# First tile of the causal stage prepared inside the dilated stage, and the first four expert blocks loaded on a partial landing count

**Trace summary.** The page is one execution under the profiler, slowest core; times in us unless marked ns, Lnnn a source line. Parts: engine busy times, 40 slices in busy tenths (PEclk is TensorE's granted clock), DMA queues, the critical chain, the costliest instruction groups (busy, mean ns, idle before and its releaser), DMA issues. The chain is left out here.

```text
span 1385.8 us, 33121 instructions
## 1 busy us (share of the span) xinstructions
PE 1311.8 (95%) x10531; PEld 1039.6 (75%) x10532; DVE 814.2 (59%) x1708; ACT 776.1 (56%) x3019; POOL 560.5 (40%) x678
## 2 busy tenths in 40 slices
PE   6999999999999869999999999998299999999997
PEld 5998888988889747777777777776166666667665
DVE  5645555445554557888898888886333433443443
ACT  6767677676676537777777777776022222222221
POOL 1556554544545122323444444445413333333333
PEclk9999999999999989999999999999589999999999
DMA  7143333433223253442333433335896555655655
GB/s 274 48 158 127 123 114 106 132 102 114 91 98 121 76 182 131 160 145 99 130 129 116 141 126 129 130 108 178 285 299 111 99 102 104 101 101 103 105 98 79
DMA packets 82636, 179.22 MB, mean 129 GB/s; under 512 B 11184, under 2 KB 12720, under 8 KB 81968
## 3 DMA queue, kind: packets, MB, share of 16 engines
q1 hardware_dynamic: 49760, 98.60, 21.2%
q0 software_dynamic: 23024, 60.86, 19.3%
q10 hardware_dynamic: 9808, 19.21, 5.0%
HBM read 93.93 MB, written 89.49 MB: 132 GB/s over the span
## 5 line engine op out<-in xcount | busy, mean ns | idle before, releaser
L1590 POOL DMA_INDIRECT out<-d_y,d_idx_out x71 | 110.7, 1559 | 253.7 <-DMA out<-d_y,d_idx_out 168.0
L1010 ACT ACTIVATE b_probs<-b_bank,b_neg_max 128x128 f32<-128x128 f32 x512 | 181.5, 399 | 31.2 <-DVE b_neg_max L1128 31.2
L255 ACT ACTIVATE a_probs<-a_bank,a_neg_max 128x64 f32<-128x64 f32 x512 | 152.7, 407 | 77.6 <-DVE a_neg_max L351 77.6
L1699 PE MATMUL d_bank<-halves,d_xg_T_hi 128*128 x568 | 186.1, 409 | 2.4 <-DVE d_xg_T_lo L1637 2.4
L429 PE MATMUL a_bank<-a_x_hi,wqkv_hi 128*128 128x256 f32 x512 | 146.6, 286 | 12.7 <-DVE wqkv_lo L303 10.2
L429 PE MATMUL a_bank<-a_x_hi,wqkv_lo 128*128 128x256 f32 x512 | 146.4, 286 | 0.0
L429 PE MATMUL a_bank<-a_x_lo,wqkv_hi 128*128 128x256 f32 x512 | 146.1, 285 | 0.0
L1641 DVE TENSOR_TENSOR d_hidden<-d_gate,d_bank 128x256 f32<-128x256 f32 x71 | 29.9, 421 | 189.5 <-ACT d_gate L1540 189.5
L898 POOL TENSOR_TENSOR b_rstd<-b_var,b_minus_half 128x1 f32<-128x1 f32 x64 | 35.8, 560 | 258.8 <-DVE b_var L1087 217.1
L255 ACT ACTIVATION_READ_ACCUMULATOR a_probs<-a_bank,a_neg_max 128x1 f32 x512 | 138.6, 301 | 0.0
L248 ACT ACTIVATE a_k_blk<-a_bank,a_bqk_sb 32x256 f32<-32x256 f32 x256 | 119.3, 466 | 33.4 <-PE a_bank L429 30.2
(11 more groups left out here) (205 smaller groups left out, 3451.1 us busy)
## 6 DMA issues: line engine op xcount, KB each, us to landing
r_xrows<-xs_dram ACTq DMA_DIRECT2D x67, 260.5 KB, 2.7
halves<-halves_dram SPq DMA_DIRECT2D x16, 1024.0 KB, 10.8
a_x_raw<-x_pairs SPq DMA_DIRECT2D x16, 512.0 KB, 4.1
weights_arena<-w POOLq DMA_DIRECT2D x32, 256.0 KB, 3.3
h_dram<-h_out SPq DMA_DIRECT2D x32, 256.0 KB, 2.0
h1b_dram<-h1b_out SPq DMA_DIRECT2D x32, 256.0 KB, 4.1
halves_dram<-chunk_hi POOLq DMA_DIRECT2D x32, 256.0 KB, 2.3
halves_dram<-chunk_lo POOLq DMA_DIRECT2D x32, 256.0 KB, 2.9
```

The source lines that it names most:

```text
L255: last = nc.scalar.activation(probs[a][:, h, :], bank[2 * a + i][:, (h % 8) * SEG:(h % 8 + 1) * SEG], ACT.Exp, bias=neg_max[a][:, h:h + 1] ...
L1010: last = nc.scalar.activation(probs[:, g, j, :], bank[g][:, j * P:(j + 1) * P], ACT.Exp, bias=neg_max[:, h:h + 1], accum_out=sums[:, h:h + 1])
L1590: pool.indirect_dma_start(out_dram, bass.IndirectOffsetOnAxis(idx_out[slot][:, 0:1], 0), y[par][:], None, compute_op=ALU.add).then_inc(add ...
L1699: last = nc.tensor.matmul(bank[2 + par][:], x[:, kt], w, start=n == 0, stop=n == 3 * KT - 1)
```

**Old kernel.**

| quantity | before |
|---|---|
| median of 3 runs | 1386.77 us (1386.61 to 1387.41) |
| profiled execution | 1387.3 us, span 1385.8 us |
| TensorE (PE) busy | 1311.8 us, 95% |
| VectorE (DVE) busy | 814.2 us, 59% |
| ScalarE (ACT) busy | 776.1 us, 56% |
| GpSimd (POOL) busy | 560.5 us, 40% |

**Reference program.**

```python
def _L0_tok_ref(x, Wqkv, b_qkv, Wout, b_out):          # dilated attention
    xs = x.reshape(B, -1, 128, D)[:, :, ::2, :]        # every second token: segments of 64
    q, k, v = split(einsum('bnld,ed->bnle', xs, Wqkv) + b_qkv)   # 16 heads of 32
    out = softmax(q @ k.T * scale) @ v
    return (out @ Wout.T + b_out).reshape(B, -1, D)
def _L0_attn_ref(x, Wq, bq, Wkv, bkv, Wo, bo):         # causal, 4 kv heads, rope
    q, k = apply_rope(x @ Wq + bq), apply_rope(k of (x @ Wkv + bkv))
    return softmax(causal(q @ k.T * scale)) @ v @ Wo + bo
def _L0_ffn_ref(x, router_w, w1, w2, w3):              # 8 experts, top 2
    topk_vals, topk_idx = top_k(x @ router_w.T, 2)
    expert_out = (silu(x @ w1[e]) * (x @ w2[e])) @ w3[e]
    return sum over the two chosen experts, weighted by softmax(topk_vals)
h = _L0_tok_ref(x, ...)
h = h + _L0_attn_ref(_layernorm(h), ...)
h = h + _L0_ffn_ref(_layernorm(h), ...)
```

**Patch.** The causal block's state for tile 0 (and all eight PSUM banks) is now made ahead of the dilated block. In the last pair of the dilated block h1 of tile 0 is loaded early, normalised, transposed, split, and projected on Wq and Wkv between the last pair's own steps; the causal block begins with tile 0's k bias and rotation, and does the split of Wo after iteration 0 instead of before it. The 16 KB-per-partition load of w3 is cut in eight, issued from tiles 9 to 15. The last dilated pair is written out by itself on TensorE and ScalarE and no longer the last turn of a loop.

In routing, GpSimd counts `rows_landed` up by one when all scatters through chunk 6 have landed (ahead of chunk 7's scatters), and again after the last. VectorE computes first a small table for blocks 0 to 3 alone (row offset, expert, and whether each block's 128 rows are all in chunks up to 6), then the full tables. Each of the four loads waits only for the count that its own rows need; TensorE starts on the small table. Pad rows are written two by SyncE and six by ScalarE (before: three and five). ScalarE's load of block 4 waits for the second count.

```diff
...
@@ -136,15 +138,17 @@
             load(2)
             store(0, 0)
             store(0, 1)
+            sp.wait_ge(h1_stored[0], 16)
+            sp.dma_start(next_h1, h1_dram[0:P, :]).then_inc(next_h1_in, 16)
             with sp.Fori(2, NPAIR - 1) as p:
                 load(p + 1)
                 store_b(p - 2, 0)
                 store_b(p - 2, 1)
                 store(p - 1, 0)
                 store(p - 1, 1)
-            for a in range(2):
-                sp.wait_ge(h1_stored[a], 16 * (NPAIR - 2))
-            sp.dma_start(next_h1, h1_dram[0:P, :]).then_inc(next_h1_in, 16)
+            sp.wait_ge(h1_stored[1], 16)
+            sp.wait_ge(tile0["xn1_done"], 1)
+            sp.dma_start(next_h1, h1_dram[P:2 * P, :]).then_inc(tile0["h1_in"], 16)
             for p in (NPAIR - 2, NPAIR - 1):
                 store_b(p - 1, 0)
                 store_b(p - 1, 1)
...
@@ -219,6 +223,10 @@
             with pool.Fori(6, NPAIR - 1) as p:
                 prepare(p, 2 * p, 2)
             prepare(NPAIR - 1, 2 * (NPAIR - 1), 1)
+            pool.wait_ge(tile0["zeroed"], 1)
+            pool.wait_ge(tile0["var1_done"], 1)
+            pool.sem_inc(pool_held, 1)
+            pool.tensor_tensor(tile0["rstd1"][:], tile0["var1"][:], tile0["minus_half"][:], ALU.pow).then_inc(tile0["rstd1_done"], 1)
             add_bo(NPAIR - 2)
             split_chunk(NTILE - 1, False)
             pool.wait_ge(chunk_stored, 2 * 16 * NTILE)
@@ -239,6 +247,9 @@
                         last = nc.scalar.activation(q_T[:, ft, :], bank[i][:, (ft % 2) * PAIR:(ft % 2 + 1) * PAIR],
                                                     ACT.Identity, bias=bqk_sb[:, ft:ft + 1], scale=SCALE)
                     last.then_inc(q_taken, 1)
+                if isinstance(p, int) and p == NPAIR - 1:
+                    act.wait_ge(tile0["xT_full"], 1)
+                    nc.scalar.copy(xT_hi[:].rearrange("p k t -> p (k t)"), bank[4][:]).then_inc(tile0["xT_hi_done"], 1)
                 for i in range(2):
                     act.wait_ge(qk_full, 4 * p + i + 3)
                     for ft in (2 * i, 2 * i + 1):
...
@@ -385,7 +397,19 @@
                 iteration(p, True, True)
 
             last = NPAIR - 1
-            scale_probs(last - 1, 0)
+            dve.wait_ge(next_h1_in, 16)
+            nc.vector.bn_stats(tile0["stats1"][:], next_h1).then_inc(tile0["stats1_done"], 1)
+            dve.wait_ge(tile0["stats1_done"], 1)
+            nc.vector.bn_aggr(tile0["mv1"][:], tile0["stats1"][:]).then_inc(tile0["mv1_done"], 1)
+            dve.wait_ge(tile0["mv1_done"], 1)
+            nc.vector.tensor_scalar_add(tile0["var1"][:], tile0["mv1"][:, 1:2], EPS).then_inc(tile0["var1_done"], 1)
+            scale_half(last - 1, 0, 0)
+            dve.wait_ge(tile0["rstd1_done"], 1)
+            nc.vector.tensor_scalar(tile0["xn1"][:], next_h1, tile0["mv1"][:, 0:1], tile0["rstd1"][:], ALU.subtract, ALU.mult).then_inc(tile0["xn1_done"], 1)
+            scale_half(last - 1, 0, 1)
+            dve.wait_ge(tile0["xT_hi_done"], 1)
+            nc.vector.tensor_tensor(xT_lo[:].rearrange("p k t -> p (k t)"), bank[4][:],
+                                    xT_hi[:].rearrange("p k t -> p (k t)").bitcast(F32), ALU.subtract).then_inc(tile0["xT_lo_done"], 1)
             take_probs_T(last - 1, 0)
             scale_probs(last - 1, 1)
             take_v(last, 0, True)
@@ -408,6 +432,9 @@
             nc.vector.tensor_tensor(y_lo[1][:].rearrange("p k t -> p (k t)"), bank[2][:],
                                     y_hi[1][:].rearrange("p k t -> p (k t)").bitcast(F32), ALU.subtract).then_inc(y_lo_done, 1)
             add_bo(last, 0)
+            dve.wait_ge(tile0["q_full"], 1)
+            dve.wait_ge(early_in, 16 * len(early_loads))
+            nc.vector.tensor_tensor(qk[:, 0:NH, :].rearrange("p h d -> p (h d)"), bank[4][:], bq_sb[:], ALU.add).then_inc(tile0["q_taken"], 1)
             take_out(last, 1, False)
             add_bo(last, 1)
 
@@ -429,6 +456,12 @@
                                 last = nc.tensor.matmul(dst, w[:, kt, e:e + P], x[:, kt, :], start=n == 0, stop=n == 3 * KT - 1)
                                 n += 1
                     last.then_inc(qk_full, 1)
+                    if i == 1 and isinstance(p, int) and p == NPAIR - 1:
+                        pe.wait_ge(tile0["xn1_done"], 1)
+                        pe.wait_ge(y_lo_done, 2 * p - 2)
+                        for kt in range(KT):
+                            t = nc.tensor.transpose(bank[4][:, kt * P:(kt + 1) * P], tile0["xn1"][:, kt * P:(kt + 1) * P], ident[:])
+                        t.then_inc(tile0["xT_full"], 1)
 
             def project_v(p, a, first):
                 if first:
...
@@ -514,8 +549,16 @@
             iteration(0, True, False)
             pe.wait_ge(early_in, 16 * len(early_loads))
             iteration(1, True, True, True)
-            with pe.Fori(2, NPAIR) as p:
+            with pe.Fori(2, NPAIR - 1) as p:
                 iteration(p, True, True)
+            iteration(NPAIR - 1, True, True)
+
+            def project_first(dst, w_hi, w_lo, products):
+
+                for n in products:
+                    x, w = ((xT_hi, w_hi), (xT_hi, w_lo), (xT_lo, w_hi))[n % 3]
+                    m = nc.tensor.matmul(dst, x[:, n // 3], w[:, n // 3], start=n == 0, stop=n == 3 * KT - 1)
...
@@ -528,10 +571,15 @@
             transpose_probs(last, 0, False)
             weigh_values(last, 0, bank[5], probs_T, pT_taken, 4 * last + 2)
             transpose_last(0)
+            pe.wait_ge(wb_split, 2)
+            project_first(bank[4][:], wq_hi, wq_lo, range(0, 4))
             project_out(last, 0, False)
             transpose_last(1)
+            project_first(bank[4][:], wq_hi, wq_lo, range(4, 7))
             weigh_values(last, 1, bank[2], last_probs_T, last_taken, 2)
+            project_first(bank[4][:], wq_hi, wq_lo, range(7, 12)).then_inc(tile0["q_full"], 1)
             project_out(last, 1, False)
+            project_first(bank[5][:, 0:PAIR], wkv_hi, wkv_lo, range(12)).then_inc(tile0["kv_full"], 1)
 
 
 def routing_state(nc, ctx, held):
...
@@ -753,7 +801,23 @@
                      halves_dram[half, e * KT:(e + 1) * KT].rearrange("k p n -> p k n")).then_inc(halves_in[e], 16)
 
 
-def causal_attention(nc, h1_dram, h1b_dram, h1, h1_stored, h1b_stored, h1b, wb_parts, small, h2_dram, xn_dram, logits, tables, w3_load, r, xs_dram, pads, halves, halves_dram, halves_in):
+def first_tile_state(nc, ctx):
+
...
@@ -836,12 +895,10 @@
             for a in range(2):
                 sp.wait_ge(h1_stored[a], 16 * NPAIR)
                 sp.wait_ge(h1b_stored[a], 16 * NPAIR)
-            load_h1(1)
+            load_h1(2)
             load_residual(0)
             for dst, src in tables:
                 sp.dma_start(dst, src).then_inc(tables_in, 16)
-            sp.dma_start(*w3_load).then_inc(consts_in, 16)
-            load_h1(2)
             load_h1(3)
 
             def iteration(t, more_h1):
@@ -867,6 +924,8 @@
             for t in range(9, 16):
                 iteration(t, True)
                 known_rows(t - 9)
+                for e in {9: (0, 1)}.get(t, (t - 8,)):
+                    sp.dma_start(w3_load[0][:, e], w3_load[1][:, e]).then_inc(consts_in, 16)
...
@@ -919,9 +975,11 @@
                 pool.tensor_copy(v[:], v_next[:]).then_inc(v_moved, 1)
 
             def iteration(i, new, mid, late, next_norm):
+                if known(i) and i == 0:
+                    rotate(i)
                 if next_norm:
                     rstd(i + 1, var1, rstd1, var1_done, rstd1_done)
-                if new:
+                if new and not (known(i) and i == 0):
                     rotate(i)
                 if mid:
                     spread_recip(i - 1)
@@ -930,7 +988,6 @@
                 if new:
                     move_v(i)
 
-            rstd(0, var1, rstd1, var1_done, rstd1_done)
             iteration(0, True, False, False, True)
             iteration(1, True, True, False, True)
             pool.wait_ge(tables_in, 16 * len(tables))
@@ -973,6 +1030,10 @@
                 known_scatter(t)
             rstd(NTILE - 1, var2, rstd2, var2_done, rstd2_done)
             expert_weights(pool, r, small["tok"], 7, ())
+            for j in range(4):
+                pool.wait_ge(r["scattered"][j], 32 * (6 if j == 0 else 7))
+                pool.sem_inc(pool_held, 1)
+            pool.sem_inc(r["rows_landed"], 1)
             for j in range(1, 4):
...
@@ -1164,11 +1222,13 @@
             def iteration(i, new, mid, late, routed, next_norm, ranked=None, weighed=None, first=None, second=None):
                 if ranked is not None:
                     take_ranks(nc, dve, r, bank[6][:, PAIR:], ranked)
-                if new:
+                if known(i) and i == 0:
+                    take_k(i)
+                elif new:
                     take_q(i)
                 if next_norm:
                     stats_of_h1(i + 1)
-                if new:
```

(91 more changed lines are left out.)

31 lines of the change are left out of this document (14 added, 17 removed).

**After the run.** Run time went down by 0.84%.

| quantity | before | after |
|---|---|---|
| median of 4 runs | 1386.98 us (1386.61 to 1387.41) | 1376.1 us (1374.43 to 1376.57) |
| ratio | | 0.9916, 95% interval 0.9905 to 0.9928 |
| profiled execution | 1387.3 us, span 1385.8 us | 1375.8 us, span 1374.3 us |
| TensorE busy | 1311.8 us | 1304.3 us |

The account below looks back on a forecast made before the run. TensorE was taken as busy nearly throughout, idling only at two boundaries. Saving 10 us at the first and 9 to 10 at the second, together 19.5, gave 1386.8 - 19.5 = 1367 us, 8 in 10 between 1361 and 1375.

Parts of the forecast that it names:

- second boundary: Where TensorE waits 19.32 us for block 0's rows, until 1003.43; forecast to save 9 to 10 us.
- offsets read and a load put block 0 in at about 993: Second boundary: after the small table at 989.5, reading offsets and one load bring block 0's rows at about 993.
- the expert stage would keep whatever block 0 gained: Behind the second boundary: the expert stage is TensorE's and keeps the 9 to 10 us saved.
- The prediction's rival: Eight expert weight loads (14.62 us) delay second count and ScalarE; with last dilated pair's stalls, 1390 us; chance slower 0.02.
- First boundary: Dilated to causal block: rotated q reaches TensorE at 494.5 to 496 instead of 506.07; 10 us saved net.
- The price of the preparation: First boundary: 2 us more work in the dilated block, some 1 us for VectorE's additions and split of Wo.

**Why the prediction was wrong.**

The direction was right and the size was not: 10.9 us instead of 19.5. The main cause: at the second boundary, where 9 to 10 us were forecast, nothing was gained. TensorE waited 19.32 us for block 0's rows before and 19.76 after, and with this part of the change undone the kernel took 1376.59 us against 1376.1 with it. Within the noise all of the gain is the first part's (tile 0 prepared in the dilated stage).

- The step that failed was "offsets read and a load put block 0 in at about 993": 3.5 us from the small table to the rows. It took 15.0. Reading eight words (the offset and the landing count of each of four blocks), one after the other, held the first load for 6.8 us (978.90 to 985.73); four such reads had been there before (990.2 to 992.9), but in the shadow of the wait for the scatters. And the load, no longer held until the pad writes and scatters had landed, ran among them and took 7.98 us to land where it had taken 2.94 (3.07 up to TensorE's start). Counted from the last ranks on TensorE, the load was issued 11.9 us later instead of 16.5, and landed 5.0 us more slowly: what the earlier issue gave, the traffic took. Both terms were shown by taking them away. With each block's words read just before its load, the wait was 13.2 us. With the pad writes and the last weights put behind the loads, the rows came about 3 us after the issue and the wait was 13.7. With both, it was 9.9, so that wait fell by what had been forecast. Of the traffic it is the pad writes: with only the weights held back (and each block's words read just before its load) the load still took 7.42 us, and the last scatters were in flight in all of these. How much they stretch it moves between executions: 5.53 us without the weights, in the kernel with the 13.2 us wait.
- These are transfers of different issuers: pads by ScalarE and SyncE, scatters by GpSimd, the load and the weights by SyncE. The page "DMA: Bandwidth & Descriptors" of the Trainium skill says (Issuing engines are not separate DMA queues) that such transfers run on the same 16 engines and interleave, whoever issued them. The trace agrees: 7.98 us among them, about 3 without the pad writes.
- The prediction also took for granted that the expert stage would keep whatever block 0 gained, since TensorE sets its pace. That would have failed next. Block 0's wait of 9.9 us came with 1379.51 us, slower than the change as it stands; a part of that is the edit's own, since GpSimd's first output then waited for its own late pad writes. For the first four blocks GpSimd adds each block's output to DRAM only after those before have landed; while the 8 MB of weights of experts 4 to 7 are loaded these scatter-adds are 8 to 10 us apart, more than TensorE's 5.2 us for a block, and GpSimd's delay reaches TensorE through ScalarE's in-order block load.
- The same was seen with smaller leads. With each block's words read just before its load, the 6.3 us lead at block 0 was 1.1 at block 8, and the kernel took 1375.07 us; with the weights held back besides until seven blocks were out, the first scatter-adds were 5.8 to 6.1 us apart, 3.3 of 4.1 us remained, and it took 1371.9 us. There the weights ran under later blocks, whose scatter-adds do not wait for all before them, and cost TensorE nothing though the scatter-adds took 7.4 us to land. The prediction's rival had named these eight loads, but as a danger to the second count and to block 4's load; in the change as it stands they cost TensorE no wait, where block 0 comes 6.3 us later.
- First boundary: 10 us forecast, and its place in time was right (rotated q forecast for 494.5 to 496, measured 494.39, 11.68 us ahead). That the total came near 10 us is in part luck. Of the lead at causal iteration 1 (8.33 us), 0.97 us was there at the start and varies between executions, and 2.4 us came from the dilated loop, whose 13 pairs took 376.4 us in all seven changed kernels against 378.75. Without both, the first part had won 5 us net: 11.4 us at the boundary, 3.05 lost in the last dilated pair and 3.35 in the causal stage's first iterations.
- The price of the preparation was forecast as 2 us of moved work before the boundary and about 1 us for VectorE's additions and the split of Wo. In the last dilated pair it was a wait: GpSimd did the power for tile 0's normalisation after it had split and stored a chunk of weights (442.54 to 447.2), and TensorE stood 2.49 us. With the power first the wait was gone and the kernel took 1373.29 us, 2.8 less than the change as it stands (2.6 by the ratios).
- Behind the boundary 3.35 us of the lead went by iteration 1's end: TensorE's wait for the spread reciprocals of the softmax grew from 1.28 to 2.77 us, and what follows it up to the transposes of x took 3.76 us instead of 2.37, at a granted clock of 0.54 (509 to 512.7 us) instead of 1.00 (518.7 to 521 before). The split of Wo, now on VectorE in that iteration (501.48 to 503.76), is the likely reason: q's bias was added at 503.68, 1.6 us after q was there, where it had followed at once, and the reciprocals behind it lost as much. The split was not moved by itself in any run. From there the lead grows again, from 8.33 to 10.03 us at the last ranks and from 9.58 at block 0 to 11.5 at the end. 1.2 us of it are in the last tile's products with Wo: from the first of the twelve to the last it is 4.84 us before, at 0.63 us a product, and 3.67 us after, where a product falls to 0.40 us on the way (granted clock 0.50 from 968 to 974 us before, 0.68 from 960 to 964.7 after). 0.6 us are in block 0 to block 1 (8.05 us before at a granted clock of 0.50, 7.46 after at 0.55). In both places the clock came back sooner, though the wait ahead was the same to within 0.5 us (2.56 and 2.50; 19.32 and 19.76). Why, and the rest of the lead, stay open.
- Not settled: why a pair of the dilated loop is 0.18 us shorter. TensorE has no wait there in either trace; its granted clock is 1.00 in both (60 to 430 us); its products for q and k have a median of 279 to 280 ns instead of 282, and 96 of them in a pair make 0.2 to 0.3 us.

**What to carry to other kernels.**

When a wait is to be cut short by starting a transfer earlier, price three things that the old wait covered: the register reads in front of the issue, the traffic among which the transfer now runs, and the next in-order chain behind it. Here they were 6.8 us, 5.0 us and 5.2 of 6.3 us. Bulk transfers that compete with such a chain can be moved to where nothing waits for each transfer in turn: the 8 MB cost TensorE nothing behind block 7. Put a small job whose result another engine needs (the power of one column) ahead of bulk work on the same engine. It cost 2.6 to 2.8 us where it was not.

**What the runs showed of the hardware.**

Reading a word of a table into a register of SyncE took 0.26 to 1.02 us, and 0.8 us on average with what follows it, in a chain of eight. The same 260 KB load landed after 2.94 us when the scatters and pads had landed and after 5.53, 7.42 and 7.98 us among them, in three kernels. An indirect scatter-add of one block landed after 4.5 to 5.0 us in the quiet part of the stage (median 4.7) and, while 8 MB of weights were loaded, after 7.4 us in the median and up to 9.5 (the kernel with the weights held back, 1043 to 1080 us). These rows are the spans of the scatter-adds in the kernel after, from 1040 to 1100 us, and of the reads of the offsets:

```profile
L1662 POOL DMA_INDIRECT out<-d_y,d_idx_out x12: 1547/1557/1566, 1041.3 to 1098.2; - x12
...
DMA to landing us min/median/max: 4.5/4.7/5.0
```

```profile
L1569 SPq TENSOR_LOAD <-d_rows_4at x4: 263/600/1016, 978.9 to 982.0; - x4
```
